# Which engine begins the stores of the list matrices in a sparse graph-attention kernel

**Trace summary.** The page is one execution under the profiler, slowest core; times in us unless marked ns, Lnnn a source line. Parts: engine busy times, 40 slices in busy tenths (PEclk is TensorE's granted clock), DMA queues, the critical chain, the costliest instruction groups (busy, mean ns, idle before and its releaser), DMA issues.

```text
span 2604.5 us, 58121 instructions
## 1 busy us (share of the span) xinstructions
PE 1392.4 (53%) x22696; PEld 1281.2 (49%) x22696; DVE 1693.5 (65%) x5375; ACT 979.7 (38%) x2108; POOL 1641.8 (63%) x2085
## 2 busy tenths in 40 slices
PE   0266544444444264556435556635786884556355
PEld 0265544444443164446435545625676773545355
DVE  6979999999998253545424445633775774676456
ACT  5568788888886111212201112211222231122122
POOL 1166565554545677777377777647777744777774
PEclk9999999999999975666655656655555556677566
DMA  8579999999996344444334444524444442445443
GB/s 299 222 298 381 368 393 397 399 405 391 410 393 251 107 117 122 116 107 118 110 78 128 103 114 113 130 72 106 106 123 111 118 116 70 106 115 139 112 123 86
DMA packets 166118, 493.12 MB, mean 189 GB/s; under 512 B 32056, under 2 KB 102288, under 8 KB 148432
## 3 DMA queue, kind: packets, MB, share of 16 engines
q1 hardware_dynamic: 120192, 400.90, 41.8%
q0 software_dynamic: 45648, 88.46, 15.8%
HBM read 445.69 MB, written 43.55 MB: 188 GB/s over the span
## 4 chain that ended last, share of the span: by engine, by line
POOL 45%; issue 18%; DVE 11%; DMA 10%; PE 9%; ACT 6%; SPq 1%; DVEq 0%; ACTq 0%; POOLq 0%
POOL arena L995 42%; DVE arena L1601 5%; DMA arena<-in_adj 5%; ACT arena L1305 4%; DMA owner_dram<-arena 3%; PE AG L1040 3%; PE AG L1177 2%; PE PT L1040 1%; POOL arena L941 1%; POOL arena L961 1%; DMA arena<-table,columns 1%; DVE arena L1836 1%; PE HN L644 1%; DVE stats L592 1%; PE ZT L644 1%
## 5 line engine op out<-in xcount | busy, mean ns | idle before, releaser
L995 POOL DMA_INDIRECT arena<-table,columns x1284 | 1215.0, 946 | 519.9 <-issue 396.4
L1601 DVE FIND_INDEX8 arena<-ones,arena 128x8 uint32<-128x136 bf16 (+15 forms) x592 | 635.4, 1080 | 0.0
L1177 PE MATMUL AG<-arena 128*128 128x129 f32 (+2 forms) x2568 | 549.7, 387 | 96.9 <-DVE arena L1836 95.9
L1177 PEld LDWEIGHTS AG<-arena 128*128 128x128 f32 x2568 | 491.7, 287 | 107.2 <-DVE arena L1836 106.7
L1305 ACT ACTIVATE arena<-arena 128x896 bf16<-128x896 int32 (+17 forms) x656 | 511.6, 861 | 55.3 <-DMA arena<-in_adj 44.6
L1699 DVE TENSOR_TENSOR arena<-PT,arena 128x768 bf16<-128x768 f32 (+8 forms) x78 | 72.5, 929 | 344.3 <-DMA arena<-table,columns 344.3
L961 POOL TENSOR_SCALAR arena<-iota_row,arena 128x128 bf16<-128x128 f32 x321 | 187.5, 601 | 171.6 <-DMA owner_dram<-arena 165.8
L1119 PE MATMUL D<-slot_mask,ident_b 128*128 128x16 bf16 (+3 forms) x252 | 48.4, 192 | 420.4 <-issue 404.8
L1383 ACT ACTIVATE arena<-arena 128x1536 f32<-128x1536 bf16 (+9 forms) x116 | 160.1, 1384 | 229.4 <-PE AG L1177 229.4
L1119 PEld LDWEIGHTS D<-slot_mask,ident_b 128*128 128x128 bf16 x252 | 27.3, 108 | 434.3 <-issue 434.2
L1040 PE MATMUL AG<-arena 128*128 128x3 bf16 x5808 | 167.7, 167 | 76.6 <-issue 41.6
(11 more groups left out here) (176 smaller groups left out, 2257.4 us busy)
## 6 DMA issues: line engine op xcount, KB each, us to landing
arena<-in_adj SPq DMA_DIRECT2D x128, 2048.0 KB, 11.3
arena<-table,columns POOLq DMA_INDIRECT x1284, 2.6
table<-hs SPq DMA_DIRECT2D x48, 270.0 KB
arena<-turned_dram SPq DMA_DIRECT2D x24, 384.0 KB
arena<-owner_dram SPq DMA_DIRECT2D x24, 384.0 KB
arena<-turned_dram SPq DMA_DIRECT2D x16, 512.0 KB
arena<-owner_dram SPq DMA_DIRECT2D x16, 512.0 KB
arena<-turned_dram SPq DMA_DIRECT2D x16, 320.0 KB
```

The source lines that it names most:

```text
L995: pool.indirect_dma_start(out=rows[0:n, c, :], out_offset=None, in_=tables[l], in_offset=bass.IndirectOffsetOnAxis(ap=columns[0:n, unit.ch ...
L1177: op = nc.tensor.matmul(AG[:, 256 * (t % 4):256 * (t % 4) + wide], turned32[n % 2][:, (c - first) * P:(c - first + 1) * P], rows[:, c, 0:w ...
L1601: op = nc.vector.max_index(where[:, i % 2, r, :], ones[:, 0:8], flags[i % 2][:, places[r]:places[r] + bounds[r + 1] - bounds[r] + 8])
```

**Old kernel.**

| What | Value |
|---|---|
| Time, median of 3 | 2600.12 us |
| Profiled execution: time, span | 2606.21 us, 2604.5 us |
| VectorE busy in the span | 1693.5 us (65%) |
| GpSimd busy | 1641.8 us (63%) |
| TensorE busy | 1392.4 us (53%) |
| ScalarE busy | 979.7 us (38%) |
| VectorE's search (L1601) | 635.4 us, 592 operations |
| ScalarE's flags (L1305) | 511.6 us, 656 operations |

**Computes.**

```python
h = relu(layernorm(x))
h = h @ W
e = leaky_relu((h @ a_src)[:, None] + (h @ a_dst)[None, :], 0.2)
e = where(adj > 0, e, -9e15)
x = x + softmax(e, axis=1) @ h
```

**Modification.** SyncE no longer stores the blocks. ScalarE issues both stores of a block right behind the copy that fills `owner_st`. It waits for its own copy to be complete between the two issues. The loads, the waits for `s_saved` and the work of the other engines are as they were.

```diff
-            def save_block(b):
-                blk = BLOCKS[b]
-                lo, hi = blk.chunk * P, (blk.chunk + blk.count) * P
-                sp.wait_ge(s_owner_st, b + 1)
-                sp.dma_start(turned_dram[:, lo:hi], turned_st[:, b % 2, 0:blk.count * P]).then_inc(s_saved[b % 2], 16)
-                sp.dma_start(owner_dram[:, lo:hi], owner_st[:, b % 2, 0:blk.count * P]).then_inc(s_saved[b % 2], 16)
...
                 if i < ITEMS:
                     load_half(i, 0)
                     load_half(i, 1)
-                if i - 1 < STEPS and i - 3 >= 0:
-                    for j in PIECES_OF[i - 3]:
-                        for b in BLOCKS_OF[j]:
-                            save_block(b)
                 if i >= 7 and (i - 7) % 4 == 0 and (i - 7) // 4 < QUADS:
                     save_table(0, (i - 7) // 4)
-            for i in range(STEPS - 2, STEPS):
-                for j in PIECES_OF[i]:
-                    for b in BLOCKS_OF[j]:
-                        save_block(b)
...
                     nc.scalar.activation(owner_st[:, b % 2, 0:blk.count * P], turn_space[:, 0:blk.count * P], ACT.Copy)\
                         .then_inc(s_owner_st, 1)
+                    lo, hi = blk.chunk * P, (blk.chunk + blk.count) * P
+                    act.dma_start(turned_dram[:, lo:hi], turned_st[:, b % 2, 0:blk.count * P]).then_inc(s_saved[b % 2], 16)
+                    act.wait_ge(s_owner_st, b + 1)
+                    act.dma_start(owner_dram[:, lo:hi], owner_st[:, b % 2, 0:blk.count * P]).then_inc(s_saved[b % 2], 16)
```

**After the run.** The kernel now needs 2.3% more time.

The changed kernel takes 2659.4 us against 2601.85 us of the kernel before beside it: 58 us more, a ratio of 1.023 (95% interval 1.0213 to 1.0248). The forecast was 2595 us.

The account below looks back on a forecast made before the run. VectorE's search was taken as the limit of the first stage, with ScalarE and the DMA engines nearly full too. The sum was 2600 - 10 (sooner early loads) + 5 (ScalarE's issues) = 2595 us, range 2577 to 2616.

Parts of the forecast that it names:

- The stores themselves start no earlier, since SyncE already stood waiting for each copy.: First stage, block stores: moving their issue to ScalarE was taken not to start them sooner; no time was counted for it.
- SyncE's wait, which was counted as pure loss: First stage: SyncE's 371.6 us of waiting for ScalarE's copies, behind which the next load stood; the change removes it.
- ... early, I put it at 10 us off VectorE's waits: Early first stage, where DMA engines are not full (share 0.77, 110 to 200 us): sooner loads save 10 us.
- I charge 5 us to the end: ScalarE, first stage: two issues for each of 84 blocks, 73 us in all, mostly absorbed by idle time; 5 us charged.
- at most 0.43 us: ScalarE, first stage: price of one store issue, two a block, so about 0.87 us for each of 84 blocks.
- earlier loads bring nothing where the DMA engines are full: First stage, as from 400 to 500 us (DMA share 1.01): loads that start sooner gain nothing.
- The other side: ScalarE's in-order issues delay flags VectorE awaits: about half of 73 us shows, less 10, about 2626 us; slower by over 0.2%: 0.30.

**Why the prediction was wrong.**

**The main cause.** The kernel became 58 us slower since the stores, on a queue of their own beside the loads', land later (median 8.8 us, before 6.5; longest 21.3, before 9.0) and hold the two staging buffers that GpSimd writes. Two runs show it. With four staging buffers of half the size and everything else as changed, the kernel took 2615.1 us, and VectorE was busy 395.59 of 400 us in the middle of the stage, where it had 356.25 with the change and 387.93 before. With the loads issued in quarters the changed kernel took 2607.3 us, while the same split in the kernel before took 2603.1 us.

The way to VectorE is the same in all the runs. GpSimd splits the keys of a later tile only behind the blocks, and VectorE waits for that split. The end of the first stage goes with this wait, while the wait for ScalarE's flags stays within 7 us of what it was (all in us, from the profiled executions):

| Kernel | VectorE idle ahead of the step that needs the split | ahead of the search, for flags | End of the stage |
|---|---|---|---|
| before | 13.1 | 23.0 | 851.0 |
| changed | 60.3 | 26.3 | 908.4 |
| changed, SyncE made to wait for the copies again | 42.3 | 29.8 | 887.8 |
| before, stores one half load later on SyncE | 45.5 | 18.5 | 885.7 |
| changed, four half-size buffers | 26.7 | 21.3 | 863.8 |
| changed, loads in quarters | 15.7 | 20.8 | 854.2 |

**The step that failed: "The stores themselves start no earlier, since SyncE already stood waiting for each copy."** The start is not where the time went: by the trace the second store of a block was issued on average 0.4 us behind the end of ScalarE's copy before and 0.04 us with the change, and the first store, which does not need the copy, 0.03 us behind it before and 1.1 us ahead of it with the change. The step left out the landing. SyncE's wait, which was counted as pure loss, kept a place in line: the stores stood ahead of the next load. Taken out, they share the DMA engines with loads in flight, packet for packet: 48 packets each in 2 us of the trace, 16 KB for a load and 1 KB for a store, so that a store of 128 packets needs about 5.3 us, where before, in 2 us, 318 rows of such stores passed and 356 of a table store with them. The Trainium skill, "DMA: Bandwidth & Descriptors", section "Queues, rings and completion order", has each DMA engine go round the queues that have work, one packet at a time, and gives 9 to 17 descriptors (commands for single pieces of a transfer) as typical of a packet. The trace agrees that the queues take turns, and a turn here was a single row: store rows came at 567.07, 567.72, 568.37 and 569.02 us, 0.65 us apart, which is the 0.61 us of one load row and the 0.05 us of one store row.

**No term for the buffers.** The profile before had GpSimd waiting 165.8 us for the stores, in 36 waits, the largest of its waits for a transfer; that was the sign that landings, not issues, were tight. The sum held no price for it. GpSimd waited 254.8 us after. Its waits reach VectorE by the split: VectorE's idle time ahead of the step that needs that split grew from 13.1 to 60.3 us. Putting the stores one half load later on SyncE's own queue, with ScalarE untouched, cost 35 us (2635.6 us).

**"... early, I put it at 10 us off VectorE's waits", for loads that start sooner.** It did not come. The loads did come sooner, and ScalarE's 39.3 us of waiting for them went. But ScalarE then waited for transposes, 97.3 us where it had 41.7, and from 110 to 200 us VectorE was busy 69.24 us, where it had 72.87. With the loads in quarters, where little of the lateness is left, it did not come either: 70.09 us, against 73.51 with the same split before.

**"I charge 5 us to the end" for ScalarE's issues.** This was about right: two spare issues behind each copy in the kernel before made it 2608.7 us, 8 us more. The price of an issue, "at most 0.43 us", was SyncE's median and not its most (1.25 us); on ScalarE the median was 0.33 us. That earlier loads bring nothing where the DMA engines are full also held: with the loads in quarters VectorE was busy 389.46 us from 400 to 800 us, against 386.45 with the same split before.

**The other side.** The strongest slow case was taken to be issues that hold up ScalarE's flags, at 2626 us. The direction was there with the wrong mechanism. The Trainium skill, "DMA: Bandwidth & Descriptors", section "Issuing engines are not separate DMA queues", says that starting transfers on more than one engine saves only the time of the issue. Here the time saved was SyncE's, whose waits moved to the flags (297.6 to 776.8 us), and the runs add that it can cost the order: the longest landing went from 9.0 to 21.3 us.

What stays open: how the 58 us divide between the loads that run ahead and the second queue. With SyncE made to wait for the copies again and the stores left on ScalarE, the kernel took 2635.3 us, so 34 of the 58 us remain with the loads held. The stores one half load later on SyncE's queue cost 35 us without a second queue, and the two shares do not simply add up. Nor is it shown how much of the gain of four buffers the kernel before would have had too.

**What to carry to other kernels.**

A wait that an issuing engine makes between two transfers also decides their order; before it is removed, ask which transfer loses its place, and whether someone waits for its landing. Small stores that free a buffer did badly here on a second queue beside loads with long packets; what helped was to keep them ahead of the loads on one queue, to shorten the load packets (2659 to 2607 us), or to add buffers (2659 to 2615 us). Read the waits for a transfer's landing first when a change moves that transfer to another queue.

**What the runs showed of the hardware.**

Two queues with work shared the DMA engines by count of packets and not by bytes, a row of one and a row of the other: 48 and 48 in 2 us with load packets of 16 KB, 164 and 167 with load packets of 4 KB. Cutting the same load of 2 MB into four loads with quarter rows cost the kernel before only 0.12% (1.0003 to 1.0022), and in the changed kernel it brought the longest landing of the other queue's stores from 21.3 to 10.3 us. A store on an empty queue of ScalarE's moved its first packet some 3.6 us after its issue while loads were under way (median of the changed kernel), and 0.84 us after it once the last load had landed.
